# Routing of a 64-expert layer: first batch's slots behind two woven pieces, four pieces woven for the others

### Which function is being tuned?

```python
# T = 2048 tokens of 512 numbers, 4 batches of 512; E = 64 experts, K = 6, CAP = 64, IS = 704
logits = x @ gate_w.T
topk_w, topk_i = jax.lax.top_k(softmax(logits), K)
pos = ...                    # rank of the token among those that chose the expert, in token order
valid = pos < CAP            # later ones are dropped
y = experts(...)             # each expert on at most CAP rows
shared = (silu(x @ sw_gate) * (x @ sw_up)) @ sw_down
return y + shared
```

### What does the change do?

The constants OPENING = 6 and WOVEN = 4 replace the common spacing of six. In batch 0, ranking, choosing and counting stand ahead of piece 0, and the slots are found behind piece 1; pieces 2 to 5 then carry the measuring and normalising of batch 1. Batches 1 to 3 weave four pieces each, with measuring and normalising of the next batch next to each other behind the third of them. Fourteen pieces follow at the end, where there were eight. All operations are the same.

```diff
@@ -546,6 +546,8 @@
     nc, x, bank, dram = pg.nc, pg.x, pg.bank, pg.dram
     E, K = E0, K0
     KEPT = UNITS0 * UNIT // P
+    OPENING, WOVEN = 6, 4
+    PIECES = OPENING + (B - 1) * WOVEN
     with ExitStack() as ctx:
         def sb(n, shape, dt=F32):
             return pg.sb(ctx, "r0_" + n, shape, dt)
@@ -686,18 +688,28 @@
                     u = g // STEP
                     shared.tensor(pe, u, g % STEP, xnT[:, :, u * UNIT:(u + 1) * UNIT], copied, 2 * u + 2)
 
-                for b in range(B):
-                    for p in range(SPACING):
-                        piece(b * SPACING + p)
-                        if p == 0 and b:
-                            choose_rest(b)
-                        if p == 3:
-                            place_batch(b)
-                        if p == 4 and b + 1 < B:
-                            turn_first(b + 1)
-                        if p == 5 and b + 1 < B:
-                            turn_rest(b + 1)
-                for g in range(B * SPACING, UNITS0 * STEP):
+                piece(0)
+                piece(1)
+                place_batch(0)
+                piece(2)
+                piece(3)
+                piece(4)
+                turn_first(1)
+                piece(5)
+                turn_rest(1)
+                for b in range(1, B):
+                    g = OPENING + (b - 1) * WOVEN
+                    piece(g)
+                    choose_rest(b)
+                    piece(g + 1)
+                    piece(g + 2)
+                    place_batch(b)
+                    if b + 1 < B:
+                        turn_first(b + 1)
+                    piece(g + 3)
+                    if b + 1 < B:
+                        turn_rest(b + 1)
+                for g in range(PIECES, UNITS0 * STEP):
                     piece(g)
 
             @block.scalar
@@ -726,22 +738,36 @@
                 root(0)
                 copies(range(TB))
                 take_logits(0)
-                for b in range(B):
-                    for p in range(SPACING):
-                        piece(b * SPACING + p)
-                        if p == 0 and b:
-                            take_logits(b)
-                        if p == 2 and b + 1 < B:
-                            root(b + 1)
-                        if p == 4:
-                            act.wait_ge(shifted, b + 1)
-                            nc.scalar.activation(value[:], value[:], ACT.Exp)
-                            nc.scalar.activation(top[:], top[:], ACT.Exp).then_inc(exp_ready, 1)
-                            if b + 1 < B:
-                                copies(range(TB * b + TB, TB * b + TB + 2))
-                        if p == 5 and b + 1 < B:
-                            copies(range(TB * b + TB + 2, TB * b + 2 * TB))
-                for g in range(B * SPACING, UNITS0 * STEP):
+                def exponentials(b):
+                    act.wait_ge(shifted, b + 1)
+                    nc.scalar.activation(value[:], value[:], ACT.Exp)
+                    nc.scalar.activation(top[:], top[:], ACT.Exp).then_inc(exp_ready, 1)
+
+                piece(0)
+                piece(1)
+                exponentials(0)
+                piece(2)
+                root(1)
+                piece(3)
+                piece(4)
+                copies(range(TB, TB + 2))
+                piece(5)
+                copies(range(TB + 2, 2 * TB))
+                for b in range(1, B):
+                    g = OPENING + (b - 1) * WOVEN
+                    piece(g)
+                    take_logits(b)
+                    piece(g + 1)
+                    piece(g + 2)
+                    if b + 1 < B:
+                        root(b + 1)
+                    exponentials(b)
+                    if b + 1 < B:
+                        copies(range(TB * b + TB, TB * b + TB + 2))
+                    piece(g + 3)
+                    if b + 1 < B:
+                        copies(range(TB * b + TB + 2, TB * b + 2 * TB))
+                for g in range(PIECES, UNITS0 * STEP):
                     piece(g)
 
             @block.vector
@@ -864,28 +890,38 @@
                 def piece(g):
                     shared.vector(v, g // STEP, g % STEP)
 
-                for b in range(B):
-                    if b == 0:
-                        rank(0)
-                    piece(b * SPACING)
-                    if b:
-                        rank(b)
+                rank(0)
+                choose()
+                count_choices()
+                piece(0)
+                piece(1)
+                shift(0)
+                weigh_places(0)
+                pick_places()
+                find_slots(0)
+                piece(2)
+                measure(1)
+                piece(3)
+                normalise(1)
+                piece(4)
+                piece(5)
+                for b in range(1, B):
+                    g = OPENING + (b - 1) * WOVEN
+                    piece(g)
+                    rank(b)
                     choose()
-                    piece(b * SPACING + 1)
+                    piece(g + 1)
                     count_choices()
-                    piece(b * SPACING + 2)
+                    piece(g + 2)
                     if b + 1 < B:
                         measure(b + 1)
-                    piece(b * SPACING + 3)
-                    if b + 1 < B:
                         normalise(b + 1)
                     shift(b)
                     weigh_places(b)
-                    piece(b * SPACING + 4)
                     pick_places()
-                    piece(b * SPACING + 5)
+                    piece(g + 3)
                     find_slots(b)
-                for g in range(B * SPACING, UNITS0 * STEP):
+                for g in range(PIECES, UNITS0 * STEP):
                     piece(g)
 
 
```

### What did one profiled run look like?

How to read it: one execution, slowest core, us unless ns; L and a number is a source line. 1 busy time by engine, 2 the same in 40 slices (tenths; PEclk the granted TensorE clock), 3 DMA queues, 4 the chain that set the end, 5 groups by cost and what they waited for, 6 DMA issues and landing times. The chain is left out here.

```text
span 1675.0 us, 19042 instructions
## 1 busy us (share of the span) xinstructions
PE 1355.2 (81%) x5751; PEld 809.5 (48%) x5753; DVE 525.0 (31%) x1366; ACT 406.9 (24%) x691; POOL 663.6 (40%) x621
## 2 busy tenths in 40 slices
PE   0138999599999999990699899789559999999996
PEld 0016676255554555540455577656335555555553
DVE  7885774011111111114410466456301111111110
ACT  3532331011111111111534111223013223323331
POOL 0561477433333333324230343046515445555553
PEclk9967999799999999995699999789869999999998
DMA  9106320189999999964430000753176555555543
GB/s 374 65 0 236 146 85 1 33 311 382 360 386 376 364 378 358 389 212 160 163 141 1 13 1 0 305 120 81 47 173 99 88 99 95 90 91 91 100 73 48
DMA packets 91390, 273.57 MB, mean 163 GB/s; under 512 B 27020, under 2 KB 29836, under 8 KB 77728
## 3 DMA queue, kind: packets, MB, share of 16 engines
q1 hardware_dynamic: 60592, 217.91, 35.1%
q0 software_dynamic: 30720, 54.69, 18.4%
HBM read 224.17 MB, written 52.90 MB: 165 GB/s over the span
## 5 line engine op out<-in xcount | busy, mean ns | idle before, releaser
L1688 PE MATMUL bank<-e_gate_up,x_res 128*128 x640 | 223.5, 493 | 0.8 <-ACT x_res L1734 0.8
L1649 POOL DMA_INDIRECT out<-x_res,e_entries x80 | 126.0, 1575 | 223.9 <-ACT x_res L1746 159.7
L1417 POOL DMA_INDIRECT total<-e_y,e_targets x64 | 91.9, 1435 | 191.5 <-ACT e_y L1513 176.8
L1708 PE MATMUL bank<-e_down,x_res 96*128 x320 | 154.0, 604 | 16.9 <-DMA e_down<-in_down 16.3
L1462 PE MATMUL bank<-e_gate_up,e_xT 128*64 128x352 f32 x1024 | 159.3, 463 | 0.7 <-ACT e_xT L1504 0.7
L505 PE MATMUL bank<-r_xnT,s_gate_up 128*128 128x256 f32 (+2 forms) x640 | 151.5, 396 | 7.3 <-DVE x_res L537 7.3
L1688 PEld LDWEIGHTS bank<-e_gate_up,x_res 128*128 128x128 f32 x640 | 117.0, 193 | 66.6 <-issue 4.3
L505 PEld LDWEIGHTS bank<-r_xnT,s_gate_up 128*128 128x128 f32 (+2 forms) x640 | 114.9, 183 | 39.7 <-issue 12.1
L514 PE MATMUL bank<-s_down,s_hT 128*128 128x512 f32 (+2 forms) x256 | 122.0, 618 | 10.3 <-DVE s_hT L532 10.3
L630 POOL DMA_INDIRECT list<-r_entries,r_slots x96 | 95.0, 989 | 84.3 <-DVE r_entries L853 56.2
L1462 PEld LDWEIGHTS bank<-e_gate_up,e_xT 128*64 128x64 f32 x1024 | 79.3, 138 | 83.1 <-issue 61.2
(11 more groups left out here) (278 smaller groups left out, 1880.7 us busy)
## 6 DMA issues: line engine op xcount, KB each, us to landing
e_gate_up<-in_gate_up SPq DMA_DIRECT2D x64, 1408.0 KB, 9.1
e_down<-in_down SPq DMA_DIRECT2D x32, 1024.0 KB, 12.4
e_down_rest<-in_down_rest SPq DMA_DIRECT2D x32, 384.0 KB, 13.5
e_gate_up<-in_gate_up SPq DMA_DIRECT2D x16, 768.0 KB, 16.6
total<-xa_zeros SPq DMA_DIRECT2D x32, 256.0 KB, 5.4
rows<-r_normed SPq DMA_DIRECT2D x32, 256.0 KB, 3.8
e_down<-in_down SPq DMA_DIRECT2D x16, 384.0 KB, 14.5
x_res<-in_x SPq DMA_DIRECT2D x4, 1024.0 KB, 9.6
```

The lines of the kernel that those rows point to most:

```text
L1417: nc.gpsimd.indirect_dma_start(out=dram[f"total0_{e}"], out_offset=bass.IndirectOffsetOnAxis(ap=targets[i][:, e:e + 1], axis=0), in_=y[i][ ...
L1649: nc.gpsimd.indirect_dma_start(out=total, out_offset=bass.IndirectOffsetOnAxis(ap=entries[:, j, 0:1], axis=0), in_=y[j % 2], in_offset=Non ...
L1688: last = nc.tensor.matmul(bank[j % 2][:, 0:2 * W], xT[j % 2][:, k, :], gate_up[:, bass.ds(e * (KC * 2 * W) + k * 2 * W, 2 * W)], start=(k ...
L1708: last = nc.tensor.matmul(bank[6 + j % 2][:], hT[0:w, c, :], down[:, bass.ds(e * (NP * D) + c * D, D)], start=(c == 0), stop=(c == NP - 1))
```

### How fast was the old version?

| what | before |
|---|---|
| time, median of 3 runs | 1671.63 us (1670.79 to 1677.07) |
| profiled execution, its own time / span | 1676.8 us / 1675.0 us |
| TensorE matmul busy | 1355.2 us, 81% |
| VectorE / ScalarE busy | 525.0 us, 31% / 406.9 us, 24% |
| GpSimd busy | 663.6 us, 40% |
| scatters of the first routing (L630) | 96, 95.0 us busy, 989 ns each |

### What was expected?

GpSimd sets the end before, with 11 us of slack on TensorE; 19 us of waits and delay, less about 3, plus 2 to 3 for clock, puts TensorE at 327 us, adding 7 to 8 us: 1679.5 us, range 1673 to 1686.

### Faster or slower?

The kernel now needs 0.55% more time.

The change made the kernel slower. Its median is 1681.71 us (15 runs) against 1671.63 us (15 runs). The ratio is 1.0055 with a 95% interval of 1.0037 to 1.0073, so it costs 9.2 us, between 6.2 and 12.2.

A forecast was written before the change was run, and what follows sets the result against it.

The forecast's parts named there:

- Which engine ends the block: First routing block: GpSimd sets the end before, TensorE has 11 us of slack; the change makes TensorE end at 327 us.
- The early slots: Batch 0's slots come about 13.5 us earlier, batch 1's only at about 218 us; GpSimd ends within 2 us of before.
- three blocks of VectorE work: Batch 0: these and four pieces no longer stand ahead of its slots, which come about 13.5 us earlier.
- TensorE's waits: Batches 1 to 3 of the routing block: 6.5 us of waits in batch 1, 7 in batch 2, 1.6 in batch 3.
- VectorE's chain: Logits to normalising, about 15.5 us in sum, against two TensorE pieces of 7 to 9 us, before the next batch's turn.
- the delay of batch 0: TensorE in batch 0: 4 us of delay, part of the 19 us of waits and delay.
- the waits that go: TensorE in the routing block: about 3 us of waits vanish, taken off the 19 us.
- The lower clock behind long waits: TensorE behind its long waits: a lower clock adds 2 to 3 us.
- The chances: Whole kernel: faster by over 0.5% 0.05, within 0.5% 0.50, slower by over 0.5% 0.45.
- The block's delay: End of the routing block: TensorE's lateness eats the slack of 11 and adds 7 to 8 us; later stages shift by that.

### Why was the prediction right?

**The main cause.** The change is slower because TensorE, which had 11 us to spare in the routing block, now ends it. The last addition behind TensorE's products (TensorE's side) moved from 309.0 to 328.8 us, while GpSimd's side, its last scatter and the 9.48 us behind it, stayed (320.3 and 320.8 us), so the block became 9.6 us longer (183.6 to 193.1 us). Most of it comes from measuring and normalising the next batch behind the counting of choices in batches of four pieces: TensorE then waits 4.80 and 5.05 us for rows to turn, and runs slower behind each wait. With measuring and normalising moved back ahead of the batch's first piece, and all else as in the change, the block took 184.5 us and the kernel 1671.71 us, the time of before.

**Which engine ends the block.** The prediction said that before it is GpSimd and that TensorE takes over. Both are shown. With a part of TensorE's work in the last unit left out, the kernel before kept its block (183.8 us), while that of the change fell from 193.1 to 187.0 us. With the last six scatters left out of the change, its block did not get shorter (194.2 us).

**The early slots bring nothing by themselves.** The forecast was slots of batch 0 about 13.5 us earlier, those of batch 1 at about 218 us, and GpSimd's end within 2 us of before. Measured: the first scatter 14.5 us earlier, the first of batch 1 at 219.07 us behind a wait of 18.66 us, the last issue 0.5 us later than before. The issues come every 1.28 us, so GpSimd's end is set by the last batch that it had to wait for and the issues from there on: before, batch 2 at 249.52 us with 48 issues; in the change, batch 1 at 219.07 us with 72. What batch 0 gains is spent in the wait for batch 1. With the new opening alone (six pieces in each batch as before), the block was 4.1 us longer than before, by GpSimd's side. But with measuring and normalising also moved ahead, batch 1's slots came at 214.46 us and GpSimd's side ended 4.1 us earlier than before, hidden behind TensorE's. The prediction speaks of three blocks of VectorE work that no longer stand ahead of the first slots; by the code it is two, measuring and normalising. The time it gave was right.

**TensorE's waits.** Forecast 6.5 us in batch 1, 7 in batch 2, 1.6 in batch 3 and 4 of delay in batch 0. Measured 1.54 + 4.80 = 6.3 us, 2.28 + 5.05 = 7.3 us, 1.67 us, and 4.1 us at the first product of the second matrix (the down pieces), which starts at 185.19 us instead of 181.08. The way to get them was to lay VectorE's chain (logits, ranking, choosing, counting, measuring, normalising; forecast about 15.5 us) against the two pieces TensorE has in that time. From the end of TensorE's logits to the turn of the next batch it was 15.8 us in batch 1 and 14.7 us in batch 2, with two pieces of 9.3 and 7.1 us to fill it. The Trainium skill, on its page "Perfetto Trace Analysis", section "Optimization Strategy", advises to look for the gaps of the engine that matters, to find what it waits for, and to make that start sooner; here the normalising that started sooner gave back 8.6 us.

**The terms of the sum.** TensorE's side was forecast 18 us later and came 19.7 us later. No term was far off. The waits and the delay of batch 0 were put at 19.1 us and measured 19.4; the waits that go were put at 3 us and measured 2.9 (four waits, 4.7 us in sum, stood behind batch 0's in the kernel before, and two of 0.91 us stay). The lower clock behind long waits was put at 2 to 3 us: the turn and the piece behind the two long waits took 1.94 + 4.35 and 1.94 + 5.37 us, where 1.04 and 3.62 or 3.67 us are seen at the full clock, so 1.6 and 2.6 us more, less the 1.7 us which one such place cost before: 2.5 us. A piece behind the wait in batch 0 took 5.36 us, 1.7 more, but that lies within the 4.1 us of delay and is not added again. This makes 19.0 us; 0.7 us over many short steps was not told apart. The forecast also rounded its own sum, 19 less 3 plus 2 to 3, down to 18. No run changed the clock alone, so its share is read from the trace only. For the block, 8.8 us of later opening stand against the 7 to 8 forecast; its length grew by 9.6 us because it also began 0.8 us earlier in the one execution.

**The sum.** Forecast 1679.5 us in a range of 1673 to 1686, measured 1681.71. The chances were laid 0.50 on a move within 0.5% and 0.45 on slower by more; the measured 0.55% lies just on the slower side, and its interval (0.37 to 0.73%) covers both. The block's delay of 8.8 us at its end was passed on, as the prediction said: two later stages start 10.9 us (780.42 for 769.57) and 9.2 us later (1064.87 for 1055.64) in the profiled executions. Their spans differ by only 1.0 us, because everything from the second of these stages on took 8.2 us less in the one of after. The medians of 15 runs differ by the whole 10 us, so this is taken for a difference between two executions; its cause is open.

**The two halves.** With the weave alone (four pieces in each of batches 1 to 3, batch 0 as before) the block took 188.6 us (+5.0), and with the opening alone (batch 0 in the new order, six pieces in the others) 187.7 us (+4.1). Together that is nearly the 9.6 of both, but by different ways: the weave moved TensorE's side by 15.5 us of which 11 were slack, the opening moved TensorE's by 3.3 and GpSimd's by 3.3. That the two come near the whole is therefore chance. Once the slack is gone, the opening's delay counts in full on TensorE: its side ends at 324.5 us with the weave alone and 4.2 us later, at 328.8, with both.

### What carries over to other kernels?

Two engines ran side by side in this block, and the end was the later of two sums; a reordering has to be costed on both, with the slack of the other written down first. Starting a queue earlier is worth nothing unless the batches that it will wait for come earlier too. When independent work is woven between the steps of a chain, thinning it out leaves TensorE with less to do in just the stretch where the other engine's chain is longest; put what the next batch needs (here measuring and normalising) ahead of the chain, not behind it. Here that gave back 8.6 of the 9.6 us.

### What did the runs show of the hardware?

The clock that TensorE was granted fell around these waits. Windows view of the kernel after, around the wait at 203 to 208 us (stretch, its length, busy time of each engine, granted clock, DMA share, GB/s):

```profile
198.00:203.00 5.00, 3.68 (x17) 2.92 (x16) 4.66 (x11) 1.27 (x2) 1.94 (x2) 1.00 0.02 1
203.00:208.40 5.40, 0.39 (x2) 0.13 (x3) 4.89 (x18) 1.89 (x3) 0.00 (x0) 0.67 0.01 2
208.40:210.10 1.70, 1.69 (x8) 1.70 (x9) 1.67 (x5) 0.00 (x0) 0.00 (x0) 0.50 0.57 218
210.20:214.40 4.20, 4.20 (x19) 3.60 (x18) 3.64 (x11) 2.78 (x5) 0.00 (x0) 0.83 0.68 252
217.00:220.00 3.00, 3.00 (x16) 2.64 (x16) 1.16 (x6) 0.78 (x2) 0.93 (x1) 1.00 0.34 120
```

It is at the upper level of 2.4 GHz before, on average 0.67 in the stretch of 5.4 us with 0.39 us of matmuls, at the lower level of 1.2 GHz (0.50) while the tiles are turned, and back at 1.00 some microseconds later. So a wait of 4.8 us cost 6.4 us. The moment of the fall differs between executions: in batch 0 of the kernel after, behind a wait of 3.56 us, the eight turns still ran at 1.00 (1.17 us) and the first 2.8 us of the piece behind them at 0.55; in the kernel with six scatters fewer the turns behind the same wait took 1.97 us, and everything behind them came 1 us later.

GpSimd's last scatter is followed by 9.48 us until the next block opens, to the hundredth the same in the four kernels where GpSimd ended last. In this time the program waits for all scatters to report completion, and then all engines meet at the end of the block. Where VectorE came last, the meeting took 0.3 us. So most of the 9.48 us is probably the completion; the trace does not tell the two apart.

A change of ScalarE's function table took 1.28 us here, and the next function started 0.01 us behind it. Timeline of the kernel after, ScalarE:

```profile
171.98 0.20 ACT L719 ACTIVATE r_sd<-r_var 128x4 f32<-128x4 f32 x1 [5.64 <-DVE r_var L787]
172.21 1.28 ACT L522 ACT_TABLE_LOAD   x1
173.50 0.66 ACT L522 ACTIVATE s_silu<-bank 128x256 f32<-128x256 f32 x2
```

The Trainium skill, on its page "ScalarE: Activation LUTs", section "What ACT_TABLE_LOAD costs", gives about 1.28 us for the load, which this trace confirms, and about 1.38 us more for a drain at each switch; here the whole way from the end of the square root (172.18 us) to the start of the next function is 1.3 us, so no drain is seen.
